# Self-attention scores of a decoder layer: fp32 with stacked positions for the short groups of a row, query positions by DMA

### What is the reference?

```python
q, k, v = split_heads(x @ Wq + bq), split_heads(x @ Wk + bk), split_heads(x @ Wv + bv)
scores = einsum('bhid,bhjd->bhij', q, k)
rel    = einsum('bhid,pd->bhip', q, rel_key)            # 256 distances
rel_idx = clip(j - i + 255, 0, 255)
bias   = take_along_axis(rel, rel_idx, axis=3)
logits = where(j <= i, (scores + bias) * hd ** -0.5, -inf)
attn   = softmax(logits)
out    = einsum('bhij,bhjd->bhid', attn, v)
```

### What does the change do?

The groups run in ascending order. The first six groups of a row use whole fp32: one matmul with the keys and one with the band, in which the lower 64 rows of `q_pos` and of `toep` carry the mask. The other ten keep three f32r products with the keys; the band takes two, as high and low positions, and high and low bands, are stacked on 128 rows. The positions no longer come from matmuls: the projected queries are also computed with tokens on the partitions, written to DRAM, and read back by eight DMAs for each 128 tokens (8 x 16 pieces of 64 bytes each); ScalarE and VectorE split them for the long groups. The halves of queries and keys are split once a row by ScalarE and GpSimd.

```diff
-ORDER = [g for k in range(G // 2) for g in (G - 1 - k, k)]
+FULL = 6
+LARGE = [gg for gg in range(2 * G) if gg % G >= FULL]
...
+        def load_q_pos(eng, b, c, positions):
+            spread = q_scratch[b, c * P:(c + 1) * P].rearrange("(s u) d h -> u d s h", u=QI)
+            for i in positions:
+                rows = HD * (QI - 1 - i)
+                eng.dma_start(q_pos[rows:rows + HD, c % 2, :, H * i:H * (i + 1)], spread[i]).then_inc(ld_qpos[b * T + c], 16)
...
+            sp.wait_ge(a_prep, 1)
+            sp.dma_start(q_scratch[0].rearrange("(t p) d h -> p t d h", p=P), q_nat).then_inc(sc_w[0], 16)
...
+            for c in range(2, NB * T):
...
+                sp.wait_ge(pe_sa, GT * T * (c - 1))
+                load_q_pos(sp, c // T, c % T, range(QI))
...
+            def high_halves(b):
...
+                copy(qT_high[:], qT[b][:], a_half)
+                copy(kT_high[b][:], kT[b][:], a_half)
+            def pos_halves(gg):
...
+                for half in range(2):
+                    copy(pos_high[k][half * ROWS:(half + 1) * ROWS].rearrange("p (t n) -> p t n", t=GT), tiles, a_pos)
...
-            def repeat_q(gg):
...
-                        last = pe.matmul(bank[:, 7, n * 2 * P:(n + 1) * 2 * P],
-                                         repeat[half][:].rearrange("p a i d -> p (a i d)"), tiles[:, half],
-                                         start=(half == 0), stop=(half == 1), skip_group_check=True)
...
-                for q, band in ((0, toep_high), (0, toep_low), (1, toep_high)):
-                    for t in tiles:
...
-                for t in tiles:
-                    pe.matmul(bank[:, t, q0[t]:q0[t] + QI], pos_of[:], future[:], start=False, stop=True,
-                              skip_group_check=True).then_inc(pe_sa, 1)
+                if g < FULL:
+                    if near:
+                        pe.matmul(bank[:, t, 0:near], q_heads[k][:, rows], kT[b][:, 0:near], start=True, stop=True)
+                    pe.matmul(bank[:, t, near:n], q_heads[k][:, rows], kT[b][:, near:n], start=True, stop=False)
+                    pe.matmul(bank[:, t, near:n], q_pos[:, gg // T % 2, GT * (gg % T) + t, :], toep[:, band],
+                              start=False, stop=True).then_inc(pe_sa, 1)
+                    return
+                for m, (q, keys) in enumerate(((0, kT_high), (0, kT_low), (1, kT_high))):
+                    pe.matmul(bank[:, t, 0:n], q_split[q][k][:, rows], keys[b][:, 0:n], start=(m == 0), stop=False,
+                              skip_group_check=True)
+                pe.matmul(bank[:, t, near:n], pos_high[k][:, rows], toep_parts[:, band], start=False, stop=False,
+                          skip_group_check=True)
+                pe.matmul(bank[:, t, near:n], pos_low[k][:, rows], toep_mask[:, band], start=False, stop=True,
+                          skip_group_check=True).then_inc(pe_sa, 1)
...
-            def spread_q(gg):
...
-                dve.tensor_tensor(q_pos[gg % 2][:].rearrange("p n a (i h) -> p (n a) i h", h=H),
-                                  bank[:, 7, :].rearrange("p (m i h) -> p m i h", i=QI, h=H),
-                                  pick[:].unsqueeze(1).unsqueeze(3).broadcast_to([P, GT, QI, H]), ALU.mult).then_inc(v_qpos, 1)
+            def pos_rest(gg):
...
+                dve.tensor_tensor(out, tiles, high.bitcast(F32), ALU.subtract).then_inc(v_pos, 1)
```

More of the change, by code:

```diff
@@ L47, in chunks @@
     return -(-GI * (g + 1) // P)
-ORDER = [g for k in range(G // 2) for g in (G - 1 - k, k)]
-TR0 = [sum(chunks(k) for k in ORDER[:n]) for n in range(G + 1)]
+TR0 = [sum(chunks(k) for k in range(g)) for g in range(G + 1)]
 NTR = TR0[G]
@@ L95 @@
 Q, MEM, K, V = range(4)
-V_PREP, PE_PREP = 5, 4
+A_PREP, V_PREP, PE_PREP = 2, 3, 5
+HALVES = (1, 17)
 A_PJ, V_PJ = 3, 8
@@ L130, in decoder_layer @@
         toep = sb("toep", [P, BAND])
[L131 to L136, removed]
+        toep_parts, toep_mask = sb("toep_parts", [P, BAND], F32R), sb("toep_mask", [P, BAND], F32R)
+        scale_row = sb("scale_row", [1, P])
+        bq_row = sb("bq_row", [1, E])
         wq_scaled = sb("wq_scaled", [P, E])
@@ L147, in decoder_layer @@
         xT = sb("xT", [P, S])
-        qT_high, qT_low = [[sb(f"qT_{name}{b}", [P, S], F32R) for b in range(NB)] for name in ("high", "low")]
+        qT = [sb(f"qT{b}", [P, S]) for b in range(NB)]
+        kT = [sb(f"kT{b}", [P, S]) for b in range(NB)]
+        qT_high, qT_low = [sb(f"qT_{name}", [P, S], F32R) for name in ("high", "low")]
         kT_high, kT_low = [[sb(f"kT_{name}{b}", [P, S], F32R) for b in range(NB)] for name in ("high", "low")]
+        outT_b = sb("outT_b", [P, NP, S])
+        q_nat = outT_b[:, 0, :].rearrange("p (t d h) -> p t d h", t=T, d=HD)
         v_sb = [sb(f"v_sb{b}", [P, T, E]) for b in range(NB)]
[L151 to L154, removed]
+        q_heads = [sb(f"q_heads{k}", [P, GI * H]) for k in range(2)]
+        q_split = [[sb(f"q_split_{name}{k}", [P, GI * H], F32R) for k in range(2)] for name in ("high", "low")]
+        q_pos = sb("q_pos", [P, 2, P // QI, QI * H])
+        pos_high = [sb(f"pos_high{k}", [P, GI * H], F32R) for k in range(2)]
+        pos_low = [sb(f"pos_low{k}", [P, GI * H], F32R) for k in range(2)]
+        prob_all = sb("prob_a", [P, 2, GT * S])
+        prob_a = [prob_all[:, k, :].rearrange("p (t n) -> p t n", t=GT) for k in range(2)]
         stat_a = sb("stat_a", [P, 3, 2, GT])
@@ L209, in decoder_layer @@
         ld_pair = [sem("ld_pair0"), sem("ld_pair1")]
-        rel_w, a_toep, v_toep = sem("rel_written"), sem("a_toeplitz_high"), sem("v_toeplitz_low")
-        v_zero, g_zero, v_first = sem("v_zeroed"), sem("g_zeroed"), sem("v_first")
-        pe_rep, v_qpos = sem("pe_repeated"), sem("v_q_pos")
+        sc_w = [sem(f"scratch_written{b}") for b in range(NB)]
+        ld_qpos = [sem(f"q_pos_loaded{n}") for n in range(NB * T)]
+        rel_w, a_toep, v_toep, g_toep = sem("rel_written"), sem("a_toeplitz_high"), sem("v_toeplitz_low"), sem("g_toeplitz_mask")
+        v_zero, g_zero = sem("v_zeroed"), sem("g_zeroed")
+        a_half, g_half, a_pos, v_pos = sem("a_high_halves"), sem("g_low_halves"), sem("a_pos_high"), sem("v_pos_low")
         g_const, v_set, v_bias, pe_set, a_set = sem("g_const"), sem("v_set"), sem("v_bias"), sem("pe_set"), sem("a_set")
@@ new lines, in _ @@
+            sp.dma_start(toep[0:ROWS, :],
+                         bass.AP(rel_scratch, 0, [[1, QI], [REL_COLS, HD], [1, BAND]])).then_inc(ld_toep, 16)
+            sp.wait_ge(sc_w[0], 16)
+            sp.wait_ge(v_zero, 3)
+            load_q_pos(sp, 0, 0, range(QI // 2))
+            load_q_pos(sp, 0, 1, range(QI))
+            sp.dma_start(wo_sb[:], wo).then_inc(ld_b, 16)
+            sp.dma_start(xwo_sb[:], xwo.rearrange("(c p) n -> p c n", p=P)).then_inc(ld_b, 16)
+            sp.dma_start(xbo_row[:], xbo.rearrange("(a n) -> a n", a=1)).then_inc(ld_b, 16)
@@ new lines, in _ @@
+            for n, row in ((1, bo), (2, xbo)):
+                sp.dma_start(bias_rows[:, n, :],
+                             row.rearrange("(a n) -> a n", a=1).broadcast_to([P, E])).then_inc(ld_b, 16)
+            sp.dma_start(bcols[:, 2:3], ln_g.rearrange("(p a) -> p a", a=1)).then_inc(ld_b, 16)
+            sp.dma_start(bcols[:, 3:4], ln_b.rearrange("(p a) -> p a", a=1)).then_inc(ld_b, 16)
+            sp.dma_start(ctx_sb[:], ctx.rearrange("b m e -> (b m) e")).then_inc(ld_b, 16)
+            sp.dma_start(wg_sb[:], wg).then_inc(ld_b, 16)
@@ L315, in _, with low_halves @@
             pool.memset(before[:], 1.0).then_inc(g_const, 1)
-            masked(before[:], -1, -1, [[1, P]], ALU.is_ge, 0.0, 13)
+            masked(before[:], -1, -1, [[1, P]], ALU.is_ge, 0.0, 14)
             pool.iota(rank[:], [[-1, NE]], base=NE, channel_multiplier=0, allow_small_or_imprecise_dtypes=True).then_inc(g_const, 1)
+            def low_halves(b):
+                for n, (low, whole, high) in enumerate(((qT_low, qT[b], qT_high), (kT_low[b], kT[b], kT_high[b]))):
+                    pool.wait_ge(a_half, 2 * b + n + 1)
+                    pool.tensor_tensor(low[:], whole[:], high[:].bitcast(F32), ALU.subtract).then_inc(g_half, 1)
@@ L319, in build @@
             def build(gg):
[L321 to L331, removed]
+                k, b, g = gg % 2, gg // G, gg % G
@@ new lines, in build @@
+                if g == 0:
+                    pool.wait_ge(a_prep, b * A_PREP + 2)
+                if gg >= 2:
+                    pool.wait_ge(pe_sa, GT * (gg - 1))
+                if g < FULL:
+                    parts = ((q_heads[k], qT[b][:, GI * g:GI * (g + 1)]), )
+                else:
+                    if g == FULL:
+                        pool.wait_ge(g_half, 2 * b + 1)
+                    parts = [(q_split[n][k], half[:, GI * g:GI * (g + 1)].bitcast(F32)) for n, half in enumerate((qT_high, qT_low))]
@@ new lines, in build, with future_zero @@
+                for out, cols in parts:
```

(152 more changed lines are left out.)

154 lines of the change are left out of this document (72 added, 82 removed).

### Where does the old version spend its time?

One profiled execution on the slowest core, in us unless ns is written; L12 is line 12 of the kernel. 1 busy time (PEld: TensorE's weight loads), 2 busy tenths in 40 slices (PEclk: granted clock), 3 DMA queues, 4 the chain that ended last, 5 costly groups with the idle time before them and its releaser, 6 DMA issues.

```text
span 646.3 us, 13799 instructions
## 1 busy us (share of the span) xinstructions
PE 560.4 (87%) x5051; PEld 432.7 (67%) x5051; DVE 406.0 (63%) x1177; ACT 279.1 (43%) x776; POOL 211.5 (33%) x350
## 2 busy tenths in 40 slices
PE   5899998989998989877898998899788998889983
PEld 3676666767766666556776776778666777778641
DVE  4344554454565655568677777774777777776456
ACT  1323233333333344334555555554455555555242
POOL 4344455465455545413111212111211212111124
PEclk9778888898888899987999999999999999999997
DMA  4100000000000000000000000000000000000001
GB/s 132 40 2 2 1 1 1 2 1 2 1 2 1 1 1 18 1 1 17 9 11 17 16 16 18 13 7 17 18 1 18 17 16 16 2 2 2 1 0 33
DMA packets 15753, 7.69 MB, mean 12 GB/s; under 512 B 2305, under 2 KB 15698, under 8 KB 15698
## 3 DMA queue, kind: packets, MB, share of 16 engines
q1 hardware_dynamic: 14898, 6.68, 3.8%
q10 hardware_dynamic: 800, 0.27, 0.2%
HBM read 6.41 MB, written 0.53 MB: 11 GB/s over the span
## 4 chain that ended last, share of the span: by engine, by line
PE 64%; DVE 18%; ACT 9%; issue 6%; POOL 1%; DMA 1%; DVEq 0%; ACTq 0%; POOLq 0%; SPq 0%
PE bank L587 15%; PE bank L664 9%; PE bank L947 8%; PE bank L671 6%; PE bank L775 5%; PE bank L707 4%; DVE stat_b L1142 4%; PE bank L944 4%; PE bank L640 3%; DVE probT_b L1235 2%; ACT prob_a L468 2%; ACT prob_b L484 2%; DVE stat_a L1074 2%; ACT probT_b L439 1%; PE bank L976 1%
## 5 line engine op out<-in xcount | busy, mean ns | idle before, releaser
L344 POOL TENSOR_SCALAR prob_b<-prob_b,stat_b 128x544 f32<-128x544 f32 x64 | 45.9, 718 | 243.2 <-DVE stat_b L1148 243.2
L468 ACT ACTIVATE prob_a<-bank,stat_a 128x488 f32<-128x488 f32 (+42 forms) x128 | 60.3, 474 | 131.9 <-DVE stat_a L1074 131.9
L484 ACT ACTIVATE prob_b<-bank,stat_b 128x544 f32<-128x544 f32 x128 | 90.4, 711 | 34.5 <-DVE stat_b L1142 33.5
L363 POOL TENSOR_SCALAR prob_a<-prob_a,stat_a 128x488 f32<-128x488 f32 (+42 forms) x128 | 60.8, 481 | 130.6 <-DVE stat_a L1079 130.6
L1142 DVE TENSOR_REDUCE stat_b<-bank 128x1 f32<-128x544 f32 x128 | 91.5, 715 | 11.5 <-PE bank L775 11.0
L1074 DVE TENSOR_REDUCE stat_a<-bank 128x1 f32<-128x488 f32 (+42 forms) x128 | 50.8, 420 | 69.5 <-PE bank L674 69.2
L439 ACT ACTIVATE probT_b<-bank 128x512 f32<-128x512 f32 x64 | 38.2, 597 | 106.4 <-PE bank L587 106.4
L587 PE MATMUL bank<-ident,prob_b 128*128 128x128 f32 (+1 forms) x576 | 81.4, 283 | 0.0
L947 PE MATMUL bank<-probT_b,v_pair 128*64 128x128 f32 x1024 | 70.7, 281 | 0.0
L587 PEld LDWEIGHTS bank<-ident,prob_b 128*128 128x128 f32 (+1 forms) x576 | 61.7, 140 | 12.9 <-issue 5.9
L587 PE MATMUL bank<-ident,prob_a 128*128 128x128 f32 (+3 forms) x320 | 63.1, 332 | 1.2 <-POOL prob_a L363 1.2
(11 more groups left out here) (178 smaller groups left out, 1148.3 us busy)
## 6 DMA issues: line engine op xcount, KB each, us to landing
w_pair<-in_L_xattn_Wkv SPq DMA_DIRECT2D x32, 64.0 KB, 1.9
w_pair<-in_L_xattn_Wq SPq DMA_DIRECT2D x16, 64.0 KB, 1.9
w_pair<-in_L_xattn_Wm SPq DMA_DIRECT2D x16, 64.0 KB, 1.9
xwo_sb<-in_L_xattn_Wo SPq DMA_DIRECT2D x1, 512.0 KB
we_sb<-in_L_ffn_W SPq DMA_DIRECT2D x1, 512.0 KB
out_x<-prob_a SPq DMA_DIRECT2D x2, 256.0 KB, 2.5
x_sb<-in_x SPq DMA_DIRECT2D x1, 256.0 KB, 3.6
x_sb<-in_x ACTq DMA_DIRECT2D x1, 256.0 KB, 4.0
```

Of the source, the lines that this page charges most:

```text
L344: pool.tensor_scalar(row, row, stat_b[:, 2, 0:1], 1.0, ALU.mult, ALU.mult).then_inc(g_nb, 1)
L363: pool.tensor_scalar(row, row, stat_a[:, 2, gg % 2, t:t + 1], 1.0, ALU.mult, ALU.mult).then_inc(g_na, 1)
L468: act.activation(prob_a[gg % 2][:, t, 0:n], bank[:, t, 0:n], ACT.Exp, bias=stat_a[:, 0, gg % 2, t:t + 1], scale=1.0, accum_out=stat_a[:, 1 ...
L484: act.activation(prob_b[i][:, h, :].rearrange("p (c n) -> p c n", c=2), bank[:, 2 * h:2 * h + 2, 0:KH], ACT.Exp, bias=stat_b[:, 0, h:h + 1 ...
```

### What were the times without the change?

| | before |
|---|---|
| time, median of 3 runs | 649.95 us (646.73 to 650.46) |
| the profiled execution: its time | 648.77 us |
| its span | 646.3 us |
| TensorE busy, whole span | 560.4 us (87%) |
| VectorE, ScalarE, GpSimd busy | 406.0, 279.1, 211.5 us |
| mean granted TensorE clock | 0.928 |
| chain that ended last: PE, DVE, ACT | 64%, 18%, 9% |

### What did the forecast say?

The prediction took TensorE to bound the self-attention, about 260 of the 646 us. Its terms, 22 + 11 + 4 + 10 - 7, came to 40 us saved, for a forecast of 610 us, range 588 to 638.

### Faster or slower?

The kernel now needs 5.1% less time.

The change makes the kernel faster: 614.91 us (614.13 to 620.39, 4 runs) against 649.45 us, a ratio of 0.9493 with a 95% interval of 0.943 to 0.9555. That is 34.5 us by the medians. Executions fall into a faster and a slower state, and all ratios are of fast ones; of the profiles shown, only that of the kernel with fp32 in two groups of a row is of a slow one (643.5 us, which also counts in that kernel's median), and it serves for the kind of a difference, not for its size.

A forecast was written before the change was run, and what follows sets the result against it.

The forecast's parts named there:

- the fp32 term: Self-attention, short groups: whole-fp32 scores with fewer, cheaper matmuls save about 11 us over 12 groups.
- the others together: All terms but fp32: 22 us repeat matmuls, 4 us other 20 groups, 10 us position waits, less 7 us costs.
- the repeat matmuls' own time: Self-attention, TensorE: removing the matmul that repeats positions, 0.7 us on the path in each of 32 groups, saves 22 us.
- the waits behind them: Self-attention: TensorE waits 20.1 us for positions that VectorE spreads; half, 10 us, taken as saved.
- the new splits: Self-attention: ScalarE's and VectorE's new splitting work fits their idle time (busy 48.4 and 74.4 of 130 us).
- the way to start: Before the first self-attention scores: the new DRAM round trip costs 3 us.
- the long groups' matmuls: Other 20 groups: dropping two small mask matmuls and tile-size switches, but losing pairing by row halves, saves 4 us.
- the doubled projection and the longest group at the end: Self-attention: the query projection done twice and a longest group coming last cost about 4 us.
- A row read wrongly: fp32 score matmuls in the profile before: 128 columns taken to cost 1.92 / 8 = 0.24 us each.
- The rival that was named: Short groups in a row: softmax chain idles TensorE, clock stays low, fp32 costs double, 658 us; chance of slower 0.08.

### Why the time fell as much as was forecast, but from other terms

The forecast was 610 us, within 588 to 638; the kernel takes 614.9. The way was right and the sum came near, and the terms did not hold. That the sum came near is luck in part: the fp32 term was about half of what was measured, and the others together more than twice it (29 us forecast, 13 measured).

The main cause of the 34.5 us has two parts, as measured by taking the first back out of the kernel after. The larger is fp32 in the short groups, which run at a higher granted clock with it and need no split of queries and positions: with only two instead of six groups of a row in fp32, and all else as after, the kernel took 637.1 us, a ratio of 0.981 instead of 0.949, so that four groups a row bring 20 us. The smaller, some 13 us, is the rest of the change together: positions by DMA, stacked bands, ascending order, fp32 in the first two groups. What fp32 alone would bring to the kernel before, and what the stacked bands bring, was not run.

**fp32 in the short groups.** The forecast put this at 11 us for six groups a row, from fewer and cheaper matmuls. This term was mis-sized: four of the groups gave 20 us. It counted the matmuls at one clock for both forms. In groups 2 to 5 of the first row TensorE was granted 0.92 of its full clock with fp32, over 21.3 us, which by length times clock is 19.6 us at the full clock. In f32r, which scores by products of a high and a low half of each number, in the kernel before with ascending order and positions made for two groups only, they took 29.1 us at 0.57, which is 16.6 us at the full clock. So by this estimate the stretch is no shorter with fp32 but for the clock; the score matmuls alone save some 2 us of it (two of 0.22 us instead of five of 0.11 us in each of 16 tiles, at the full clock). A kernel that kept the splitting of queries and positions in those groups and changed only their matmuls to fp32 took 623.5 us: it gained 12 of the 20 us, at a clock of 0.97 and 0.78 in the two rows; the other 9 us are the splitting on GpSimd, ScalarE and VectorE that fp32 spares. Idle time is not what holds the clock down there: in the 29.1 us at 0.57 TensorE was recorded busy for 29.1 us. The Trainium skill says on the page "TensorE: Matmul & The Clock Gate", Part 1, that the gate is set "based on how busy the PE has been recently"; in this row the recorded busy share alone does not tell the clock. Nor does fp32 work help by being added: one useless fp32 matmul in each tile of the f32r form cost 8.6 us (644.7 us), with the clock at 0.66 in these groups. In the first row TensorE came to these groups at the lower level in both forms. It rose at about 36 us with fp32 and at 54 us in the f32r kernel above, both times while it ran the projections of the second row, which stand among these groups. What in the mix of work sets the clock stays open.

**The making of positions.** The forecast took 22 us for the repeat matmuls' own time and 10 us for the waits behind them. The total was near, the split was wrong: with the positions made for the first two groups only and reused by the others, the kernel before took 613.6 us (34 us less); with the matmuls still running for every group but not read, 620.2 us. So, by the ratios, the matmuls cost 5.5 us, and the spreading on VectorE with the wait for it 28 us. TensorE's records overlap, so that leaving the matmuls out took 13.7 us and not the 25.9 us of their own records off its busy time in the stage, and 4.2 us of waits came in their place. The spreading and its wait cost more than idle time: without them, idle time fell by 12.9 us (26.3 to 13.4), and TensorE's clock over the stage was 0.90 instead of 0.86.

**What gave a part of that back.** The forecast said that the new splits fit into idle time of ScalarE and VectorE and that the way to start costs 3 us. The start did: the first scores began at 17.39 instead of 14.87 us. But whether work fits was decided here by its place in the engine's order, not by the busy share, and this step failed; the halves that GpSimd makes stood in no term. TensorE's idle time in the stage was 17.6 us with the positions left out of the kernel before; in the kernel after it was 31.0 us, more than the 26.3 us before the change. In the long groups it waits for the low part of the positions, which VectorE makes after the maxima of the group before (9.0 us in 13 waits); and twice, once a row, it stands still for 4 us, because GpSimd waits for ScalarE's high halves and makes the low halves of queries and keys, which no group needs yet, ahead of the next group's queries. The clock fell from 1.00 to 0.50 within a microsecond of the second of these standstills; what that cost, and another order of this work, was not run. Ascending order alone made the kernel before slower by 1.1% (656.1 us); with the positions left out as well it cost nothing (611.6 us). Leaving the positions out is thus worth 34 us, and the change, with f32r in all but two groups of a row, got 13 of them. This 34 and the 20 us of fp32 are not to be added: the one was measured in the kernel before, the other in the kernel after. How the 21 us between 34 and 13 divide is not shown beyond the waits named here. The forecast's 4 us for the long groups' matmuls and its 4 us for the doubled projection and the longest group at the end were not measured by themselves.

**A row read wrongly.** The forecast took 0.24 us for an fp32 matmul of 128 columns, as 1.92 us divided by 8. The 8 are records, two for each fp32 matmul: it was 0.48 us. The window from 11 to 12.7 us gives the clock as 1.00 there, but eight records of this shape took as long, 1.97 us, in the kernel after at a granted clock of 0.50. In the short groups at the full clock an fp32 matmul with its weight load took 0.22 us, from 8 to 128 columns alike, so the wrong division came out near the right number by luck.

**The rival that was named**, a lower clock through much of the stage in the short groups, is real: the clock was 0.73 in groups 2 to 5 of the second row, and there an fp32 matmul took 0.43 us at the lower level, twice its 0.22 us. It did not decide, since over the whole stage the clock was 0.92 against 0.86 before, and the long groups ran at 0.97 to 1.00.

### What carries over to other kernels?

Time a suspected wait by keeping the work and dropping its reader, and the work by dropping both: here matmuls that looked like 22 us cost 5.5, and what read them, with the wait for it, 28. Compare forms of a matmul at the clock that each is granted, not at one clock: in f32r and in fp32 four short groups came to 17 and 20 us at the full clock by length times clock, and took 29 and 21 us as granted. When work moves to an engine with idle time, look at what stands behind it in that engine's order; a conversion that nobody needs yet belongs behind the one that is waited for (here the wrong order stood in front of two standstills of 4 us; the other was not run).

### What did the runs show of the hardware that was not expected?

- A span in which TensorE was recorded busy for all of its 29.1 us was granted a clock of 0.57 (0.50 for the first 23.6 us); the next 62.5 us of the same kernel, longer f32r matmuls, 96% busy, were granted 1.00.
- An fp32 matmul of 128 rows into 128, with its weight load, took 0.22 us at the full clock whether it had 8 or 128 columns.
- With the positions' 64 DMAs of 128 pieces of 64 bytes each, the packets under 512 bytes went from 2,305 to 11,034, and TensorE waited for these DMAs once, for 1.0 us.
